# Cross attention: statistic scores and transposed scores issued in turns on different row groups, exponentials by halves

## The chip, the cores and the metric

The kernel runs on one core of a Trainium2 chip. The metric is the device time of one execution in microseconds; lower is better. All times below are microseconds unless ns is written. TensorE is the matmul engine (PE in the rows; PEld are its weight loads), VectorE is DVE, ScalarE is ACT, GpSimd is POOL, and SyncE (SP) issues most of the DMAs.

## The reference, cut to what matters

A two-layer decoder over 16 batches of 256 tokens with 256 channels. Its six stages, in order, are a Mamba block, a cross attention with a mask (cross0), a quantized MLP, a self attention (self1), a cross attention without a mask (cross1), and an attention with a mixture of experts. The change touches the two cross attentions, which share one function of the kernel. Each takes 16 heads of 16 channels and a context of 120 rows for each batch:

```python
q = heads(layernorm(x) @ wq + bq); k = heads(ctx @ wk + bk); v = heads(ctx @ wv + bv)
score = einsum('bhqd,bhkd->bhqk', q, k) / 4          # 256 x 120 for each head
attn = softmax(where(mask, score, -inf))             # cross0; cross1 has no mask
x = x + einsum('bhqk,bhkd->bhqd', attn, v) @ wo + bo
```

## The kernel before, in words

**Two sets of scores.** The softmax subtracts the greatest score of each token and head. The kernel therefore computes the scores twice. The first set, here the *statistic scores* (tokens on the partitions, `scores`, PSUM tile `ps_s` of two banks), is only read by VectorE, which takes the greatest of each 120 (`tops`). These maxima are transposed (`turn_tops`), copied by ScalarE (`take_top`) and moved by eight DMAs into an extra row of the queries (`move_tops`). The second set, here the *transposed scores* (context rows on the partitions, `scores_T`, PSUM tile `ps_t` of four banks), contracts over 17 rows, the 17th of which subtracts the maximum, so that ScalarE can take the exponential straight from PSUM (`exps`, into `prob`). `weigh` multiplies with V, `turn_o`, `normalize_tile`, `turn_ao` and `project` finish the batch, and `add_out` adds it to X.

**Row groups.** A head has 16 channels, and the four heads of a group lie at partitions 0, 32, 64 and 96, so a matmul of one head uses one group of 32 rows of the array. A piece of statistic scores (`STEPS`, four for each batch) has 8 matmuls with 120 columns, on two row groups, 2p and 2p+1. A call of `scores_T` (two for each batch, c = 0 and 1) has 8 matmuls with 256 columns, on all four. Everything is float32, and each such matmul appears as two records in the rows, so a piece or a call has x16. In cross0 each piece begins with four bf16 matmuls that write the mask (L1433) and each call of `scores_T` with four others (L1470).

**The order.** Each engine runs a program written out by hand, with semaphores. TensorE's loop over i works on three batches at once: it finishes batch i-1, does the transposed scores and `weigh` of batch i, the statistic scores of batch i+2, and the queries of batch i+3. The statistic scores have one buffer: a piece waits until VectorE has read the piece before it (`after(pe, top_ready, ...)`). One bank, `ps_f`, carries in turn the transposed maxima, the transposed input, the queries, the transposed attention output and the projection. At i = 14 and 15 there are no statistic scores left, at i = 13 to 15 no queries. In this loop each batch has, in order: `turn_o` tile 0, `scores_T` c=0, `turn_tops`, `turn_o` tile 1, piece 0, `weigh` c=0, piece 1, `turn`, `scores_T` c=1, piece 2, `turn_ao`, `weigh` c=1, `queries`, piece 3, `project`.

**The self attention** in between (L1993 to L2048) has pieces of statistic scores with 256 columns and halves of transposed scores with 256 columns, and issues them row by row in turns on opposite row groups (`both_scores` there). The change does not touch it.

Of the kernel before, what the change touches and what calls it, by code (L numbers as in the profile page):

```python
# [23 lines left out]
P = 128  # L24
# [1007 lines left out]
def cross(nc, A, X, ident, identb, kind, dealt=None, scratch=None, mv=None, ahead=False):  # L1032
# [9 lines left out]
    STEPS = [(p, a) for p in range(2) for a in range(2)]  # L1042
# [3 lines left out]
    with Stage(nc, kind) as st:  # L1046
# [46 lines left out]
        def _(sp):  # L1093
# [15 lines left out]
            def shift_queries(i):  # L1109

                sp.wait_ge(q_ready, i + 1)
                if i >= QB:
                    sp.wait_ge(scoredT, (i - QB + 1) * DC)
                sp.dma_start(q[1][i % QB][0:112, :, :], q[0][i % QB][16:P, :, :]).then_inc(q_moved[i % QB], 16)
# [58 lines left out]
        def _(act):  # L1173
# [42 lines left out]
            def exps(i, c):  # L1216

                act.wait_ge(scoredT, i * DC + c + 1)
                after(act, weighed, (i - 1) * DC + c + 1)
                nc.scalar.activation(prob[c][:, :, :, :].rearrange("p j a n -> p j (a n)"), ps_t[0:NK, :, :],  # L1220
                                     ACT.Exp).then_inc(prob_ready, 1)
# [31 lines left out]
            for i in range(B + 1):  # L1253
# [4 lines left out]
                if i < B:  # L1258
                    take_o(i, 0)
                if i + 3 < B:  # L1260
                    take_xnT(i + 3)
                if i < B:
                    exps(i, 1)
# [8 lines left out]
        def _(dve):  # L1272
# [22 lines left out]
            def take_q(i):  # L1295

                dve.wait_ge(q_ps, i + 1)
                after(dve, scoredT, (i - QB + 1) * DC)
# [60 lines left out]
            for i in range(B + 1):  # L1359
                if i > 0:  # L1360
                    normalize_tile(i - 1, 0)
                    normalize_tile(i - 1, 1)
                if i + 2 < B:
                    for n in range(3):
                        tops(i + 2, n)
                if i + 3 < B:
                    take_q(i + 3)
                if i + 2 < B:
                    tops(i + 2, 3)
# [10 lines left out]
        def _(pe):  # L1380
# [39 lines left out]
            def scores(i, n):  # L1420

                p, a = STEPS[n]
# [13 lines left out]
                for t in range(LT):  # L1436
                    for c in range(DC):
                        for jj in range(2):
                            rows = slice(32 * (2 * p + jj), 32 * (2 * p + jj) + HD)
                            e = 2 * t + c  # L1440
                            mm = nc.tensor.matmul(ps_s[:, jj, e * NK:(e + 1) * NK], q[a][i % QB][rows, c, t * P:(t + 1) * P],  # L1441
                                                  kT[a][rows, c, i * NK:(i + 1) * NK], start=not masked, stop=True,
                                                  skip_group_check=True)
                mm.then_inc(scored, 1)
# [14 lines left out]
            def scores_T(i, c):  # L1459

                pe.wait_ge(top_moved, NTOP * (i + 1))
                if i * DC + c > 0:
                    pe.wait_ge(prob_ready, i * DC + c)
                else:
                    pe.wait_ge(v_taken, B // 2)
                    pe.wait_ge(kT_taken, CHUNKS * DC)
                    pe.wait_ge(zeroed, 2)
                if masked:
                    for j in range(4):
                        nc.tensor.matmul(ps_t[0:NK, j, :], identb[0:NK, 0:NK],  # L1470
                                         maskTb[:, i:i + 1, :].broadcast_to([NK, 2, S]), start=True, stop=False,
                                         skip_group_check=True)
                for a in range(2):
                    for j in range(4):
                        rows = slice(32 * j, 32 * j + HD + 1)
                        mm = nc.tensor.matmul(ps_t[0:NK, j, a * S:(a + 1) * S], kT[a][rows, c, i * NK:(i + 1) * NK],  # L1476
                                              q[a][i % QB][rows, c, :], start=not masked, stop=True, skip_group_check=True)
# [1578 lines left out]
```

## Time and profile before

| | |
|---|---|
| median of 3 runs | 3480.41 (3462.2 to 3494.49) |
| the profiled execution, its own time | 3472.03 |
| its span, first to last instruction | 3469.8 |
| mean granted TensorE clock | 0.90 |
| PE busy | 2919.1 (84% of the span) |
| DVE, ACT, POOL busy | 68%, 48%, 33% |

The profiled execution is 8 below the median. The clock is a share of TensorE's full speed of 2.4 GHz; the other level is 0.5, which is 1.2 GHz. "Busy" of PE covers pipelined records that overlap, so a high share doesn't mean that the array works at its peak.

### The profile page before, as it was taken

What the parts mean: (1) busy time and instruction counts of PE and PEld (TensorE: products, weight loads), DVE (VectorE), ACT (ScalarE), POOL (GpSimd) and SP (SyncE); (2) the same over time, 40 slices, a digit from 0 to 9 for tenths busy, and PEclk for the clock granted to TensorE, in tenths of its full rate; (3) what the DMA queues carried; (4) which work ended last, traced back from release to release, by engine and by line L of the source; (5) the groups of instructions that cost most, each with busy time, mean ns of one, the idle gap of its engine ahead of it and who ended that gap; (6) DMA issues with size and microseconds to landing.
All of it is one profiled execution on the core that took longest, in us unless ns stands there. A gap on an engine that the chain in (4) does not pass through costs nothing. (4 is left out here: it accounts for less than half of the span.)

```text
span 3469.8 us, 60158 instructions
## 1 busy us (share of the span) xinstructions
PE 2919.1 (84%) x21554; PEld 2098.7 (60%) x21563; DVE 2347.0 (68%) x5371; ACT 1664.6 (48%) x3106; POOL 1140.9 (33%) x772
## 2 busy tenths in 40 slices
PE   5888888888779997477589999999889978987997
PEld 3666666666556775244355555555456756876987
DVE  5999999999963444799756666666334435653665
ACT  3666667667642342345324455555434435642332
POOL 2888888888830000000000000000000002234666
PEclk9989999999987998788869999999878988967999
DMA  3212121212110001000110111111011230034553
GB/s 126 98 49 98 49 97 49 97 49 97 49 65 21 16 13 36 18 0 1 36 19 11 21 21 21 21 21 21 6 64 31 52 54 17 1 150 172 187 196 126
DMA packets 59716, 197.31 MB, mean 57 GB/s; under 512 B 12607, under 2 KB 36927, under 8 KB 49511
## 3 DMA queue, kind: packets, MB, share of 16 engines
q1 hardware_dynamic: 54215, 179.91, 16.3%
q0 software_dynamic: 5280, 14.44, 1.1%
q8 instruction: 140, 2.29, 0.3%
q14 instruction: 81, 0.66, 0.1%
HBM read 153.46 MB, written 15.36 MB: 49 GB/s over the span
## 5 line engine op out<-in xcount | busy, mean ns | idle before, releaser
L360 POOL TENSOR_TENSOR mamba_u<-mamba_dtx,mamba_bc 128x1024 f32<-128x1024 f32 x256 | 598.5, 2362 | 144.2 <-PE mamba_ps_y L623 144.1
L446 ACT ACTIVATE mamba_ps_decay<-mamba_dt,mamba_a 128x256 f32<-128x256 f32 x1024 | 426.2, 463 | 218.6 <-DVE mamba_hc L533 153.0
L524 DVE TENSOR_TENSOR_SCAN mamba_ps_decay<-mamba_ps_decay,mamba_u 128x1024 f32<-128x1024 f32 x192 | 439.3, 2288 | 11.1 <-POOL mamba_u L360 11.1
L1778 ACT ACTIVATE self_prob<-self_ps_t 128x1024 f32<-128x1024 f32 x256 | 255.1, 1023 | 199.8 <-DVE self_ps_t L1887 169.5
L2005 PE MATMUL self_ps_s<-self_qk 16*128 16x256 f32 x1968 | 297.3, 422 | 56.4 <-DVE self_top L1876 48.3
L2031 PE MATMUL self_ps_t<-self_qk 20*128 20x256 f32 x2048 | 302.1, 416 | 1.8 <-ACT self_prob L1778 1.8
L1876 DVE CUSTOM_DVE_ANT_0 self_sums<-self_ps_s,self_bias 128x256 f32<-128x256 f32 x492 | 179.3, 421 | 154.6 <-PE self_ps_s L2005 140.8
L1310 DVE TENSOR_REDUCE cross_top<-cross_ps_s 128x8 f32<-128x960 f32 x128 | 148.2, 1158 | 192.7 <-PE cross_ps_s L1441 192.7
L1716 POOL TENSOR_TENSOR self_ao<-self_part 128x512 f32<-128x512 f32 x16 | 20.4, 1277 | 778.2 <-DVE self_part L1904 778.2
L2005 PEld LDWEIGHTS self_ps_s<-self_qk 16*128 16x128 f32 x1968 | 177.9, 195 | 151.9 <-DVE self_top L1876 93.8
L533 DVE TENSOR_TENSOR mamba_hc<-mamba_ps_decay,mamba_bc 128x1024 f32<-128x1024 f32 x192 | 235.1, 1224 | 9.9 <-DVE mamba_ps_decay L524 2.6
L623 PE MATMUL mamba_ps_y<-ident,mamba_hc 128*128 128x128 f32 x1536 | 190.6, 278 | 52.6 <-DVE mamba_hc L533 52.6
L1220 ACT ACTIVATE cross_prob<-cross_ps_t 120x2048 f32<-120x2048 f32 x64 | 120.2, 1878 | 236.4 <-PE cross_ps_t L1476 236.4
L1169 POOL TENSOR_TENSOR X<-X,cross_bo 128x512 f32<-128x512 f32 x32 | 40.2, 1266 | 527.8 <-ACT cross_xn L1199 423.7
L623 PEld LDWEIGHTS mamba_ps_y<-ident,mamba_hc 128*128 128x128 f32 x1536 | 172.4, 142 | 62.1 <-DVE mamba_hc L533 61.5
L1869 DVE TENSOR_REDUCE self_top<-self_ps_s 128x4 f32<-128x1024 f32 x123 | 150.5, 1224 | 84.5 <-PE self_ps_s L2005 84.5
L2031 PEld LDWEIGHTS self_ps_t<-self_qk 20*128 20x128 f32 x2048 | 181.3, 192 | 9.2 <-ACT self_prob L1778 5.6
L1441 PE MATMUL cross_ps_s<-cross_kT,cross_q 16*128 16x120 f32 x2048 | 164.1, 304 | 9.5 <-DVE cross_top L1310 5.5
L1441 PEld LDWEIGHTS cross_ps_s<-cross_kT,cross_q 16*128 16x128 f32 x2048 | 141.2, 207 | 42.2 <-issue 20.8
L524 DVE TENSOR_TENSOR_SCAN mamba_u<-mamba_ps_decay,mamba_u 128x1024 f32<-128x1024 f32 x64 | 146.3, 2286 | 21.7 <-POOL mamba_u L360 20.6
L2873 PE MATMUL experts_ps_h<-experts_yT,dealt 128*128 128x128 f32 x1248 | 150.1, 279 | 8.1 <-ACT X L2803 7.3
L2873 PEld LDWEIGHTS experts_ps_h<-experts_yT,dealt 128*128 128x128 f32 x1248 | 146.4, 195 | 16.5 <-ACT X L2803 11.9
(423 smaller groups left out, 6351.2 us busy)
## 6 DMA issues: line engine op xcount, KB each, us to landing
mamba_bc<-mamba_rows SPq DMA_DIRECT2D x32, 2048.0 KB, 9.5
dealt<-in_moe_w_dram SPq DMA_DIRECT2D x39, 1024.0 KB
self_qk<-self_stage SPq DMA_DIRECT2D x128, 96.0 KB, 3.8
cross_q<-cross_q SPq DMA_DIRECT2D x32, 224.0 KB, 3.0
experts_got<-rows SPq DMA_DIRECT2D x39, 128.5 KB, 2.3
X<-in_x_dram SPq DMA_DIRECT2D x4, 1024.0 KB, 8.7
cross_q<-cross_topT SPq DMA_DIRECT2D x256, 2.0 KB
scratch<-X SPq DMA_DIRECT2D x16, 256.0 KB, 6.8
```

The lines of the kernel that those rows point to most:

```text
L360: nc.gpsimd.tensor_tensor(u[:, g % NU, :, :], dtx[k][:, m:m + 1, :].broadcast_to([P, Q, N]), bc[k][:, Q * q:Q * (q + 1), :], ALU.mult).the ...
L446: ins = nc.scalar.activation(decay_of(g)[:, s, :], dt[k][:, m, :], ACT.Exp, scale=a[:, m, Q * q + s:Q * q + s + 1])
L524: nc.vector.tensor_tensor_scan(flat(h_of(g)), flat(decay_of(g)[:, :, :]), flat(u[:, g % NU, :, :]), 0.0, ALU.mult, ALU.add).then_inc(h_rea ...
L533: nc.vector.tensor_tensor(hc_of(g), h_of(g), bc[k][:, NS + Q * q:NS + Q * (q + 1), :], ALU.mult).then_inc(hc_dve, 1)
L623: mm = nc.tensor.matmul(ps_y[:, r, :], hc_of(g)[:, j, r * P:(r + 1) * P], ident[:, :], start=False, stop=(q == QG - 1 and j == Q - 1), is_ ...
L1441: mm = nc.tensor.matmul(ps_s[:, jj, e * NK:(e + 1) * NK], q[a][i % QB][rows, c, t * P:(t + 1) * P], kT[a][rows, c, i * NK:(i + 1) * NK], s ...
L1778: nc.scalar.activation(prob[n % RING][:, 2 - 2 * e:4 - 2 * e, :, :].rearrange("p j a n -> p j (a n)"), ps_t[1 - e][:, :, :], ACT.Exp).then ...
L1869: nc.vector.tensor_reduce(top[i % 2][:, :, e:e + 2].rearrange("p t j -> p j t"), banks[:, :, :].rearrange("p j (t k) -> p j t k", t=LT), AX.X,
L1876: ins = nc.vector.tensor_tensor_reduce(out=sums[:, n % 2, jj * LT + t, :], in0=banks[:, jj, t * S:(t + 1) * S], in1=bias[:, t, :], scale=1 ...
L2005: mm = nc.tensor.matmul(banks[:, jj, t * S:(t + 1) * S], qk[a][i % RING][at:at + K_SCORE, 0, c, t * P:(t + 1) * P], qk[a][i % RING][at:at ...
L2031: mm = nc.tensor.matmul(ps_t[1 - e][:, j % 2, a * S:(a + 1) * S], qk[a][i % RING][at:at + K_FULL, 1 + s, c, kc * P:(kc + 1) * P], qk[a][i ...
L2873: mm = nc.tensor.matmul(ps_h[k][:, f * P:(f + 1) * P], w1[p][:, c, at:at + P], yT[:, c * P:(c + 1) * P], start=(c == 0), stop=(c == DC - 1))
```

## The change

The order of the pieces becomes (a outer, p inner), so that pieces 0 and 2 use row groups 0 and 1, and pieces 1 and 3 use row groups 2 and 3. The transposed scores are cut into four halves (`HALVES`): c = 0 with heads j = 2, 3, then c = 0 with j = 0, 1, then the same for c = 1. Half k always lies on the two row groups that piece k doesn't use. TensorE issues one matmul of the half, then two of the piece, four times over (`both_scores`). The order of the other steps changes with it: `weigh` c=0 moves behind all four mixed groups, next to `turn_ao` and `weigh` c=1; `turn` and `queries` move ahead. ScalarE takes the exponential of a half at a time, VectorE takes its maxima and the two `normalize_tile` in turns. Counts in waits change to match; no matmul, DMA or buffer is added.

```diff
-    STEPS = [(p, a) for p in range(2) for a in range(2)]
+    STEPS = [(p, a) for a in range(2) for p in range(2)]
+    HALVES = [(c, h) for c in range(DC) for h in (1, 0)]
+    NH2 = len(HALVES)
...
-            def exps(i, c):
-                act.wait_ge(scoredT, i * DC + c + 1)
+            def exps(i, k):
+                c, h = HALVES[k]
+                act.wait_ge(scoredT, i * NH2 + k + 1)
                 after(act, weighed, (i - 1) * DC + c + 1)
-                nc.scalar.activation(prob[c][:, :, :, :].rearrange("p j a n -> p j (a n)"), ps_t[0:NK, :, :],
-                                     ACT.Exp).then_inc(prob_ready, 1)
+                nc.scalar.activation(prob[c][:, 2 * h:2 * h + 2, :, :].rearrange("p j a n -> p j (a n)"),
+                                     ps_t[0:NK, 2 * h:2 * h + 2, :], ACT.Exp).then_inc(prob_ready, 1)
...
                 if i + 1 < B:
                     take_top(i + 1)
                 if i < B:
-                    take_o(i, 0)
+                    exps(i, 1)
                 if i + 3 < B:
                     take_xnT(i + 3)
                 if i < B:
-                    exps(i, 1)
+                    exps(i, 2)
+                    exps(i, 3)
+                    take_o(i, 0)
...
             for i in range(B + 1):
-                if i > 0:
-                    normalize_tile(i - 1, 0)
-                    normalize_tile(i - 1, 1)
-                if i + 2 < B:
-                    for n in range(3):
+                for n in range(len(STEPS)):
+                    if i + 3 < B and n == 3:
+                        take_q(i + 3)
+                    if i + 2 < B:
                         tops(i + 2, n)
-                if i + 3 < B:
-                    take_q(i + 3)
-                if i + 2 < B:
-                    tops(i + 2, 3)
+                    if i > 0 and n < LT:
+                        normalize_tile(i - 1, n)
...
+            def scores_part(i, n, e):
+                (p, a), t, c = STEPS[n], e // DC, e % DC
+                for jj in range(2):
+                    rows = slice(32 * (2 * p + jj), 32 * (2 * p + jj) + HD)
+                    mm = nc.tensor.matmul(ps_s[:, jj, e * NK:(e + 1) * NK], q[a][i % QB][rows, c, t * P:(t + 1) * P],
...
+            def scores_T_wait(i, k):
+                c, h = HALVES[k]
+                pe.wait_ge(top_moved, NTOP * (i + 1))
...
+                else:
+                    pe.wait_ge(prob_ready, i * NH2 + k - 1)
+                if masked:
+                    for j in (2 * h, 2 * h + 1):
...
+            def scores_T_part(i, k, e):
+                (c, h), a, j = HALVES[k], e // 2, 2 * HALVES[k][1] + e % 2
+                rows = slice(32 * j, 32 * j + HD + 1)
...
+            def both_scores(i, n):
+                more, here = i + 2 < B, i < B
+                if more:
+                    scores_wait(i + 2, n)
+                if here:
+                    scores_T_wait(i, n)
+                for e in range(4):
+                    if here:
+                        scores_T_part(i, n, e)
+                    if more:
+                        scores_part(i + 2, n, e)
...
             def weigh(i, c):
-                pe.wait_ge(prob_ready, i * DC + c + 1)
+                pe.wait_ge(prob_ready, i * NH2 + 2 * c + 2)
...
             def turn_ao(i):
                 pe.wait_ge(ao_ready, (i + 1) * LT)
                 if i + 4 < B:
-                    pe.wait_ge(xnT_ready, i + 5)
+                    pe.wait_ge(q_ready, i + 5)
...
             for i in range(B + 1):
+                both_scores(i, 0)
                 if i > 0:
                     turn_o(i - 1, 0)
-                if i < B:
-                    scores_T(i, 0)
                 if i + 1 < B:
                     turn_tops(i + 1)
-                if i > 0:
-                    turn_o(i - 1, 1)
-                if i + 2 < B:
-                    scores(i + 2, 0)
-                if i < B:
-                    weigh(i, 0)
-                if i + 2 < B:
-                    scores(i + 2, 1)
+                both_scores(i, 1)
                 if i + 3 < B:
                     pe.wait_ge(topT_ready, i + 2)
                     turn(i + 3)
+                if i > 0:
+                    turn_o(i - 1, 1)
+                both_scores(i, 2)
+                if i + 3 < B:
+                    queries(i + 3)
+                both_scores(i, 3)
                 if i < B:
-                    scores_T(i, 1)
-                if i + 2 < B:
-                    scores(i + 2, 2)
+                    weigh(i, 0)
                 if i > 0:
                     turn_ao(i - 1)
                 if i < B:
                     weigh(i, 1)
-                if i + 3 < B:
-                    if i > 0:
-                        pe.wait_ge(aoT_ready, i)
-                    queries(i + 3)
-                if i + 2 < B:
-                    scores(i + 2, 3)
                 if i > 0:
                     project(i - 1)
```

## Rows read from the trace of the kernel before

**Rows 1.** The page, the span in 40 slices: granted TensorE clock in tenths.

```profile
PEclk9989999999987998788869999999878988967999
```

**Rows 2.** Busy PE, PEld, DVE, ACT, POOL; clock, DMA: cross0, cross1, self1.

```profile
1119.73:1323.70 203.97, 201.09 (x2038) 144.86 (x2037) 95.60 (x253) 79.22 (x97) 12.67 (x10) 1.00 0.05 15
2621.16:2808.90 187.74, 181.25 (x1774) 131.28 (x1773) 86.95 (x210) 78.66 (x97) 12.66 (x10) 0.89 0.21 42
1980.00:2400.00 420.00, 392.52 (x4346) 242.32 (x4348) 287.84 (x1001) 218.24 (x284) 12.78 (x10) 1.00 0.12 19
```

**Rows 3.** Timeline of VectorE in cross1: `add_out` of batches 0 and 1.

```profile
2621.16 0.69 DVE L1336 TENSOR_TENSOR X<-X,cross_ps_f 128x512 f32<-128x512 f32 x1 [0.78 <-PE cross_ps_f L1526]
...
2636.66 0.69 DVE L1336 TENSOR_TENSOR X<-X,cross_ps_f 128x512 f32<-128x512 f32 x1 [0.77 <-PE cross_ps_f L1526]
```

**Rows 4.** Timeline of TensorE in cross1, part of one batch (start, us, what).

```profile
2621.48 1.14 PE L1476 MATMUL cross_ps_t<-cross_q,cross_kT 17*120 17x256 f32 x16
2622.55 0.33 PE L1457 MATMUL cross_ps_f<-ident,cross_top 128*128 128x128 f32 x1
2622.83 0.63 PE L1503 MATMUL cross_ps_o<-ident,cross_o 128*128 128x128 f32 x4
2623.39 1.15 PE L1441 MATMUL cross_ps_s<-cross_kT,cross_q 16*128 16x120 f32 x16
...
2625.80 1.15 PE L1441 MATMUL cross_ps_s<-cross_kT,cross_q 16*128 16x120 f32 x16
2626.89 0.66 PE L1407 MATMUL cross_ps_f<-ident,cross_xn 128*128 128x128 f32 x4
2627.47 1.14 PE L1476 MATMUL cross_ps_t<-cross_q,cross_kT 17*120 17x256 f32 x16
2628.45 1.05 PE L1441 MATMUL cross_ps_s<-cross_kT,cross_q 16*128 16x120 f32 x16
2629.43 0.66 PE L1515 MATMUL cross_ps_f<-ident,cross_ao 128*128 128x128 f32 x4
```

**Rows 5.** Timeline of TensorE in cross0, parts of one batch.

```profile
1194.12 1.03 PE L1470 MATMUL cross_ps_t<-cross_maskTb,identb 120*120 120x512 bf16 x4
1195.08 1.14 PE L1476 MATMUL cross_ps_t<-cross_q,cross_kT 17*120 17x256 f32 x16
...
1205.97 1.07 PE L1491 MATMUL cross_ps_o<-cross_prob,cross_V 120*32 120x256 f32 x16
1206.97 1.99 PE L1416 MATMUL cross_ps_f<-cross_xnT,cross_wq 128*128 128x256 f32 x8
1208.80 0.57 PE L1433 MATMUL cross_ps_s<-cross_maskb,identb 128*128 128x240 bf16 x4
1209.31 1.15 PE L1441 MATMUL cross_ps_s<-cross_kT,cross_q 16*128 16x120 f32 x16
1210.39 1.99 PE L1526 MATMUL cross_ps_f<-cross_wo,cross_aoT 128*128 128x256 f32 x8
1212.22 0.60 PE L1503 MATMUL cross_ps_o<-ident,cross_o 128*128 128x128 f32 x4
```

**Rows 6.** Timeline of TensorE in self1: one mixed group and the step behind it.

```profile
2011.90 0.48 PE L2005 MATMUL self_ps_s<-self_qk 16*128 16x256 f32 x2
2011.92 0.48 PE L2031 MATMUL self_ps_t<-self_qk 20*128 20x256 f32 x2
...
2012.98 0.39 PE L2060 MATMUL self_ps_f<-ident,self_top 128*32 128x128 f32 x2
```

**Rows 7.** Timelines of ScalarE and VectorE in cross1: an exponential and a maximum.

```profile
2622.69 1.88 ACT L1220 ACTIVATE cross_prob<-cross_ps_t 120x2048 f32<-120x2048 f32 x1 [6.34 <-PE cross_ps_t L1476]
...
2624.59 1.16 DVE L1310 TENSOR_REDUCE cross_top<-cross_ps_s 128x8 f32<-128x960 f32 x1 [0.16 <-PE cross_ps_s L1441]
```

**Rows 8.** The page's costliest groups: exponentials of self1, of half the width.

```profile
L1778 ACT ACTIVATE self_prob<-self_ps_t 128x1024 f32<-128x1024 f32 x256 | 255.1, 1023 | 199.8 <-DVE self_ps_t L1887 169.5
```

**Rows 9.** Timeline of TensorE in cross1 at i = 15: `weigh` c=0.

```profile
2837.40 1.07 PE L1491 MATMUL cross_ps_o<-cross_prob,cross_V 120*32 120x256 f32 x16 [1.16 <-ACT cross_prob L1220]
```

More of the change, by code:

```diff
@@ L1112, in shift_queries @@
                 if i >= QB:
-                    sp.wait_ge(scoredT, (i - QB + 1) * DC)
+                    sp.wait_ge(scoredT, (i - QB + 1) * NH2)
                 sp.dma_start(q[1][i % QB][0:112, :, :], q[0][i % QB][16:P, :, :]).then_inc(q_moved[i % QB], 16)
@@ L1297, in take_q @@
                 dve.wait_ge(q_ps, i + 1)
-                after(dve, scoredT, (i - QB + 1) * DC)
+                after(dve, scoredT, (i - QB + 1) * NH2)
                 for c in range(DC):
@@ L1418, in queries, with scores_wait @@
                 mm.then_inc(q_ps, 1)
-            def scores(i, n):
-                p, a = STEPS[n]
+            def scores_wait(i, n):
                 if n == 0:
@@ L1435, in scores @@
                                              start=(t == 0), stop=False, skip_group_check=True)
[L1436 to L1443, printed above, removed]
@@ L1444, in scores @@
-                mm.then_inc(scored, 1)
+            def scores_part(i, n, e):
[3 more added lines that the diff above has]
+                    mm = nc.tensor.matmul(ps_s[:, jj, e * NK:(e + 1) * NK], q[a][i % QB][rows, c, t * P:(t + 1) * P],
+                                          kT[a][rows, c, i * NK:(i + 1) * NK], start=not masked, stop=True,
+                                          skip_group_check=True)
+                if e == LT * DC - 1:
+                    mm.then_inc(scored, 1)
@@ new lines, in scores @@
+            def scores(i, n):
+                scores_wait(i, n)
+                for e in range(LT * DC):
+                    scores_part(i, n, e)
+            def scores_T_wait(i, k):
+                c, h = HALVES[k]
+                pe.wait_ge(top_moved, NTOP * (i + 1))
+                if i == 0 and k < 2:
+                    pe.wait_ge(v_taken, B // 2)
+                    pe.wait_ge(kT_taken, CHUNKS * DC)
+                    pe.wait_ge(zeroed, 2)
+                else:
+                    pe.wait_ge(prob_ready, i * NH2 + k - 1)
+                if masked:
+                    for j in (2 * h, 2 * h + 1):
+                        nc.tensor.matmul(ps_t[0:NK, j, :], identb[0:NK, 0:NK],
+                                         maskTb[:, i:i + 1, :].broadcast_to([NK, 2, S]), start=True, stop=False,
+                                         skip_group_check=True)
@@ new lines, in scores_T_part @@
+            def scores_T_part(i, k, e):
+                (c, h), a, j = HALVES[k], e // 2, 2 * HALVES[k][1] + e % 2
+                rows = slice(32 * j, 32 * j + HD + 1)
+                mm = nc.tensor.matmul(ps_t[0:NK, j, a * S:(a + 1) * S], kT[a][rows, c, i * NK:(i + 1) * NK],
+                                      q[a][i % QB][rows, c, :], start=not masked, stop=True, skip_group_check=True)
+                if e == 3:
+                    mm.then_inc(scoredT, 1)
+            def both_scores(i, n):
[9 more added lines that the diff above has]
+                        scores_part(i + 2, n, e)
@@ L1457, in turn_tops @@
                 nc.tensor.transpose(ps_f[:, 0:P], top[i % 2][:, :], ident[:, :]).then_inc(top_turned, 1)
[L1459 to L1477, printed above, removed]
-                mm.then_inc(scoredT, 1)
             def weigh(i, c):
-                pe.wait_ge(prob_ready, i * DC + c + 1)
+                pe.wait_ge(prob_ready, i * NH2 + 2 * c + 2)
                 if c:
```

2 lines of the change are left out of this document (removed).

## The prediction

> **What bounds the kernel now.** I read the page first. The two cross attentions are separate stages, some 370 and 320 us long, so the change can only move those. Then I took the busy times of a steady stretch of each [rows 2]. A stretch goes from the `add_out` of batch 0 to that of batch 11, which is 11 periods. In cross0 PE is busy in 201.09 of 203.97 us and a period is 203.97 / 11 = 18.54 us. In cross1 it is busy in 181.25 of 187.74 us, a mean period of 17.07 us. VectorE has less than half of either, ScalarE 42% at most, DMA a share of 0.21 at most. So the order and packing of TensorE's work sets the time. In cross1 a period at the full clock is 2636.66 - 2621.16 = 15.50 us [rows 3]. The difference to 17.07 us comes with a granted clock of 0.89 in that stretch, against 1.00 in cross0 and in self1 [rows 2]. It costs 187.74 - 11 x 15.50 = 17.2 us.
>
> Next I read the timeline of TensorE, start to start. Those differences are what a step takes from the engine; the durations overlap. In cross1 a call of `scores_T` takes 1.07 us (2621.48 to 2622.55), or 0.98 us with a piece straight behind it. A piece takes 2626.89 - 2625.80 = 1.09 us [rows 4]. Piece 2, straight behind a call, takes 0.98 us. In each a part of the array is idle. A piece uses two of the four row groups.
>
> **The mixed group, the term that decides.** It holds one piece (16 records on two row groups) and half a call (8 records on the other two). Its lower bound is the longer of its two parts, and that is the piece alone, 1.09 us. Half a call on two row groups is as long as a whole call on four if each group works through its own records one after the other, so 1.07 us. The nearest row is self1's group: 8 records of statistic scores and 8 of transposed ones on opposite row groups, 2011.90 to 2012.98, so 1.08 us [rows 6]. There the second kind starts 0.02 us behind the first, so opposite row groups do run together across the two kinds. Its matmuls are all 256 columns wide, while here 120 stand beside 256. The numbers balance: two 120-column matmuls on each row group for each 256-column one. The upper bound is no overlap at all. A group straight behind another saved 0.1 us (0.98 against 1.07 and 1.09), and the step behind both saves about as much again, so one behind the other they take 1.09 + 1.07 - 0.2 = 1.96 us, an estimate. I take 1.10 us, next to self1's row. Before, the same work cost 1.09 + 1.07 / 2 = 1.63 us.
>
> **A period of cross1 after.** Work on TensorE: four mixed groups 4.40; two `turn_o` at 0.56 (2622.83 to 2623.39), 1.12; `turn_tops` 0.28; `turn` 0.58 [rows 4]; two `weigh` at 1.00; `queries` and `project` at 1.83 each [rows 5]; `turn_ao`, the same shape as `turn`, 0.58. The sum is 12.62 us.
>
> Added waits. Statistic scores have one buffer. From the start of a piece to the start of its maxima is 2624.59 - 2623.39 = 1.20 us, and the maxima take 1.16 us [rows 4, 7]. So one piece starts 2.41 us after the last at the earliest, and before it did so, from 2623.39 to 2625.80 [rows 4]. Between mixed groups 0 and 1 stand only 1.10 + 0.56 + 0.28 = 1.94 us of work, which leaves 0.47 us idle. Between 1 and 2 stand 1.10 + 0.58 + 0.56 = 2.24 us, 0.17 us idle. Between 2 and 3 `queries` covers it. Queued on TensorE behind each of these waits is the half call too, so ScalarE's exponential of that half starts later, and so does the next step on the one bank `ps_f`. Nobody waits for either before `weigh`, which is four groups away. `take_q` then stands between maxima 2 and 3 on VectorE as before. At the end, `weigh` c=1 needs `take_o(i, 0)`, which ScalarE now does behind the exponentials of all four halves. The fourth follows mixed group 3 by about 1.1 us and takes 1.02 us, and `weigh` c=0 and `turn_ao` cover 1.58 of what is then about 1.8 us. I put 0.2 us idle there. Total 12.62 + 0.47 + 0.17 + 0.20 = 13.46 us, so 2.04 us less than 15.50.
>
> **A period of cross0 after.** The mask matmuls are the same number, and all stand behind the same wait. Before, they took 4 x 0.51 us (1208.80 to 1209.31) and 2 x 0.96 us (1194.12 to 1195.08) [rows 5], 3.96 us. I keep that, as halves cost half. `turn_o` beside a mask matmul is a little shorter, so I take 17.3 us, 1.2 us less than 18.54. Less is gained than in cross1 because there the waits already were hidden by masks.
>
> **What else moves.** Exponentials: one instruction of 2048 columns took 1.88 us [rows 7], and self1's of 1024 take 1.023 us [rows 8]. So 4 x 1.02 - 2 x 1.88 = 0.3 us more ScalarE for each batch, hidden: ScalarE then has 78.66 / 11 + 0.3 = 7.5 of 13.5 us [rows 2]. SP: the eight DMAs of `move_tops` start when `take_top` is done, after mixed group 0. The half of the next batch needs them ten us later. `shift_queries` is released by `take_q`, now about 5 us ahead of the next piece 0. Nothing else is queued ahead on SP but what was. `project` loses its wait for `take_q` and `turn_ao` gets it; `take_q` has then long been done. All of this costs nothing; if a DMA did land late it would show ahead of mixed group 0. Not covered: i = 14 and 15 have no pieces. There four halves at 1.07 us replace two calls, 2.1 us more. But before, TensorE waited 1.16 us for the exponential ahead of `weigh` c=0 [rows 9], and about as long at c=1, which halves hide. I take that as even. At i = 0 there is no `turn_o`, so some 0.8 us less is gained in each stage.
>
> **The sum.** 13 iterations of each stage (i = 0 to 12) have all steps: 13 x (2.04 + 1.2) = 42 us, less 1.6 for i = 0, makes 40 us. i = 13 has no `queries` to cover a wait and I count it as nothing.
>
> **The clock.** Cross1 lost 17.2 us in 11 periods to the half clock. Self1, which packs its scores as the new order does, held 1.00 over 420 us, and cross0, with more full-width matmuls in each period, held it too [rows 2]. The new cross1 does the same work in less time, which brings it nearer to those two, but with more short waits. I take half of the loss back, 8 us, with 0 and 20 as ends, and leave cross0 at 1.00. So 40 + 8 = 48 us: 3472 - 48 = **3424 us**, against the profiled execution's own 3472.03, which is 8 us below the median.
>
> **Rivals.** (1) *Long passes hold back short ones*, the case on the slower side. Records on different row groups may only start and end in the order of the program. No row shows unequal lengths side by side. Each of the eight steps of a row group with 120 columns would then last as long as one of 256 columns, and a call has four such steps in 1.07 us. So eight of them take 2 x 1.07 - 0.2 = 1.94 us, next to the bound of 1.96 without any overlap. A period of cross1 gets 4 x 0.84 = 3.4 us longer than my 13.46, so 16.8 us, and cross0's 20.7 us. Together 26 x (3.4 - 1.62) = +46 us, and no clock is given back: 3518 us. The point from which it decides is a mixed group of about 1.10 + 40 / (26 x 4) = 1.48 us. Against it: self1's quads, and the second records there which don't hold back the first ones of the next head [rows 6].
>
> The Trainium skill, "TensorE: Matmul & The Clock Gate", Part 3, "The mechanism", states just this rule: matmuls start and end in program order, only weight loads are pulled ahead. By it this rival's mixed group holds, and the sum is 3518; by self1's row it is 3424. Self1's row has equal lengths and so agrees with both.
>
> (2) *Half of the overlap is lost*: a mixed group of 1.3 us, as TensorE stands at a busy row group with matmuls for a free one behind it. The price is 26 x 4 x 0.2 = 21 us: 3445 us, or 3453 without the clock's share. (3) *The clock falls in cross0*. Its idle share grows from almost nothing to 0.8 us in each period. If it fell to cross1's 0.89, cross0 would lose some 17 us, so 3441 us. The page's slices show clocks of 0.7 to 0.9 at several places in both stages [rows 1], so it isn't far. (4) *The clock in cross1 comes back whole*, and the waits are shorter: 40 + 20 + 10 = 70 us, 3402 us.
>
> **How the numbers follow.** The forecast with its neighbourhood (3405 to 3435) 0.50, rival 4 0.12, rivals 2 and 3 together, down to a gain that can't be measured, 0.26, rival 1 0.12. The runs of before spread by 32 us, so less than 1% (35 us) can hardly be told from no change. Faster by over 1% is the forecast, rival 4 and a small part of rivals 2 and 3: 0.65. Within 1%: 0.24. Slower by over 1%: 0.11. The range leaves out most of rival 1 and the far end of rival 4: 3388 to 3480.
>
> **What would show it.** Right: in cross1 a mixed group of L1476's and L1441's successors lasts 1.1 us, a period at full clock 13.3 to 13.6 us, in cross0 17.1 to 17.5 us; TensorE waits for `cross_top` twice in each period, 0.5 and 0.2 us; exponentials of about 1.02 us; a clock in cross1 above 0.89. Wrong: mixed groups of 1.3 us or over; waits for `cross_prob` or for the DMA of `cross_topT` that grow; a clock in cross0 under 1.00 in the steady stretch.

## The result and the profile after

The changed kernel takes 3435.1 us (median of 4 runs, 3426.85 to 3441.85), the kernel before, timed beside it, 3487.01 (4 runs). The ratio is 0.9881, with a 95% interval of 0.9845 to 0.9918. So it is faster by 1.2%, and the forecast of 3424 is 11 us too low. The profiled execution took 3439.06 us with a span of 3436.9, so 33 us less than the profiled one of before (3472.03, span 3469.8).

First the windows, in the form of [rows 2]: busy PE, PEld, DVE, ACT, POOL, then clock, DMA share, GB/s. The stretches are cross0's 11 periods, cross0's iteration i = 13 (from the `add_out` of batch 11 to that of batch 12), all of self1 from its first to its last TensorE record, cross1's 11 periods, and cross1's i = 13.

```profile
1117.62:1309.57 191.95, 179.38 (x2037) 130.31 (x2036) 95.85 (x253) 81.26 (x119) 13.72 (x11) 1.00 0.06 16
1309.57:1329.44 19.87, 17.19 (x174) 11.27 (x173) 7.84 (x22) 6.06 (x8) 0.00 (x0) 0.83 0.01 2
1699.79:2516.96 817.17, 748.74 (x7328) 455.27 (x7328) 495.51 (x1751) 370.40 (x478) 20.39 (x16) 0.89 0.12 18
2622.32:2774.85 152.53, 139.98 (x1775) 104.44 (x1776) 85.87 (x210) 81.25 (x119) 13.68 (x11) 1.00 0.27 54
2774.85:2790.84 15.99, 13.32 (x151) 9.01 (x153) 6.93 (x18) 6.06 (x8) 0.00 (x0) 0.79 0.28 46
```

The same view of the kernel before, for the three stretches that [rows 2] doesn't have: i = 13 of cross0, all of self1, i = 13 of cross1.

```profile
1323.76:1340.03 16.27, 16.01 (x175) 11.20 (x174) 7.81 (x23) 5.72 (x6) 0.00 (x0) 1.00 0.01 2
1713.97:2511.10 797.13, 726.43 (x7327) 445.79 (x7328) 495.29 (x1751) 369.87 (x478) 20.43 (x16) 0.93 0.12 18
2808.87:2821.72 12.85, 12.27 (x151) 8.96 (x150) 7.03 (x18) 5.71 (x6) 0.00 (x0) 1.00 0.46 75
```

TensorE's counts in each pair of rows agree but for a few records, so the work on TensorE is the same and only its length differs. With [rows 2] the difference of the two spans, -32.9 us, falls apart like this:

| part | before | after | difference |
|---|---|---|---|
| cross0, 11 periods | 203.97 | 191.95 | -12.0 |
| cross1, 11 periods | 187.74 | 152.53 | -35.2 |
| self1, which the change doesn't touch | 797.13 | 817.17 | +20.0 |
| everything else | | | -5.7 |

The 35.2 us of cross1 are two things. A period at full clock went from 15.50 [rows 3] to 13.87 us, which is 11 x 1.63 = 17.9. The other 17.3 us are the clock, 0.89 before and 1.00 now.

Next, the timeline of TensorE over one period of cross1 (start, duration, what; in brackets the idle time ahead of it and what ended it).

```profile
2663.81 0.47 PE L1475 MATMUL cross_ps_t<-cross_q,cross_kT 17*120 17x256 f32 x1
2663.82 0.37 PE L1443 MATMUL cross_ps_s<-cross_kT,cross_q 16*128 16x120 f32 x2
...
2664.90 0.66 PE L1529 MATMUL cross_ps_o<-ident,cross_o 128*128 128x128 f32 x4
2665.39 0.27 PE L1504 MATMUL cross_ps_f<-ident,cross_top 128*128 128x128 f32 x1
2666.29 0.47 PE L1475 MATMUL cross_ps_t<-cross_q,cross_kT 17*120 17x256 f32 x1 [0.62 <-DVE cross_top L1315]
...
2668.77 0.47 PE L1475 MATMUL cross_ps_t<-cross_q,cross_kT 17*120 17x256 f32 x1 [0.30 <-DVE cross_top L1315]
...
2669.86 1.99 PE L1418 MATMUL cross_ps_f<-cross_xnT,cross_wq 128*128 128x256 f32 x8
2671.78 0.47 PE L1475 MATMUL cross_ps_t<-cross_q,cross_kT 17*120 17x256 f32 x1
...
2672.87 1.07 PE L1517 MATMUL cross_ps_o<-cross_prob,cross_V 120*32 120x256 f32 x16
2673.87 0.66 PE L1541 MATMUL cross_ps_f<-ident,cross_ao 128*128 128x128 f32 x4
2674.75 1.07 PE L1517 MATMUL cross_ps_o<-cross_prob,cross_V 120*32 120x256 f32 x16 [0.22 <-ACT cross_o L1230]
2675.75 1.99 PE L1550 MATMUL cross_ps_f<-cross_wo,cross_aoT 128*128 128x256 f32 x8
2677.68 0.47 PE L1475 MATMUL cross_ps_t<-cross_q,cross_kT 17*120 17x256 f32 x1
```

Read it start to start, as [rows 4] were read. A mixed group takes 2664.90 - 2663.81 = 1.09 us, where the same piece and half a call took 1.63. From group 0 to group 1 are 2.48 us, and from 1 to 2 again 2.48: both wait for the maxima. The first matmul of the piece starts 0.01 us behind the first of the half. `weigh` c=1 waits for ScalarE. (The idle times in brackets are those of the profile. Counted from start to start, as the prediction and the expectations below do, the three waits are 0.62, 0.41 and 0.30 us.) The period is 2677.68 - 2663.81 = 13.87 us.

The waits of TensorE in cross1's 11 periods: us in total, times, longest.

```profile
PE cross_ps_t L1475 <- DVE cross_top L1315: 10.1, 22, 0.6
PE cross_ps_o L1517 <- ACT cross_o L1230: 2.5, 11, 0.2
```

The maxima that answer to those of [rows 7], on VectorE, start 2665.07 - 2663.81 = 1.26 us behind their group:

```profile
2665.07 1.16 DVE L1315 TENSOR_REDUCE cross_top<-cross_ps_s 128x8 f32<-128x960 f32 x1 [0.47 <-PE cross_ps_s L1443]
```

Of the page, the row of clocks that answers to [rows 1], and the exponentials, now of 1024 columns at 1024 ns.

```profile
PEclk9989999999977998788779999999678989968999
...
L1223 ACT ACTIVATE cross_prob<-cross_ps_t 120x1024 f32<-120x1024 f32 x128 | 130.9, 1024 | 267.7 <-PE cross_ps_t L1475 267.7
```

### The profile page after: what moved, and what is told of

It reads as the page before. It is cut to its first block and busy times, and to the rows that moved or that the text cites. A ratio compares the mean times of both kernels' runs of the same rounds, so it can differ in the third digit from the quotient of the medians.

```text
span 3436.9 us, 60308 instructions
## 1 busy us (share of the span) xinstructions
PE 2871.8 (84%) x21562; PEld 2064.8 (60%) x21563; DVE 2347.2 (68%) x5371; ACT 1673.8 (49%) x3170; POOL 1140.5 (33%) x772
## 5 line engine op out<-in xcount | busy, mean ns | idle before, releaser
L2045 PE MATMUL self_ps_t<-self_qk 20*128 20x256 f32 x2048 | 315.2, 436 | 0.8 <-ACT self_prob L1792 0.8
L1223 ACT ACTIVATE cross_prob<-cross_ps_t 120x1024 f32<-120x1024 f32 x128 | 130.9, 1024 | 267.7 <-PE cross_ps_t L1475 267.7
L2045 PEld LDWEIGHTS self_ps_t<-self_qk 20*128 20x128 f32 x2048 | 188.4, 202 | 11.3 <-ACT self_prob L1792 5.7
L1475 PE MATMUL cross_ps_t<-cross_q,cross_kT 17*120 17x256 f32 x1024 | 152.0, 415 | 16.2 <-DVE cross_top L1315 14.9
```

The costliest lines, as they stand in the source:

```text
L2045: mm = nc.tensor.matmul(ps_t[1 - e][:, j % 2, a * S:(a + 1) * S], qk[a][i % RING][at:at + K_FULL, 1 + s, c, kc * P:(kc + 1) * P], qk[a][i ...
```

## The experiments

### Both kernels again

The changed kernel and the kernel before, as they are. A stage that the change doesn't touch had become 20 us longer, so the question was whether that repeats.

> The changed kernel once more, for a narrower interval and a second profile. Theory: 1.2% faster than before, 3435 against 3487 us at first. The trace of the change splits that into 15 us in cross0, 33 us in cross1 (18 us of it shorter periods, 17 us a clock that stayed at 1.00), and minus 16 us in the stages between, which have no edit and a lower clock. If those 16 us are chance, this profile shows the stretch from the last add_out of cross0 to the first of cross1 back near 1244 us; if the change causes them, it stays near 1260 us. Rival to the clock theory for cross1: its 1.00 was chance; then this profile has a lower clock there.

> The kernel before once more, for a second profile. If the order of before causes the half clock in cross1, the steady stretch of 11 periods again takes some 187 us at a clock near 0.89. If it was chance, the stretch is nearer to 171 us, 11 periods of 15.50 us.

The changed kernel: ratio 0.9887 (0.9859 to 0.9915), median 3438.84 us. Its stretches repeat to 0.1 us: cross0 191.97, self1 817.12, cross1 152.54 at clock 1.00, and 1260.12 us from the last `add_out` of cross0 to the first of cross1. The kernel before took 3468.51 us, with 1246.24 us in that stretch. Self1 and cross1's 11 periods of this second look at it:

```profile
1705.51:2507.25 801.74, 732.25 (x7328) 448.12 (x7328) 495.29 (x1751) 370.11 (x478) 20.40 (x16) 0.92 0.12 18
2613.98:2805.41 191.43, 184.46 (x1773) 133.81 (x1772) 86.93 (x209) 78.53 (x97) 12.66 (x10) 0.88 0.20 42
```

So the low clock in the old cross1 (0.88 and 0.89) belongs to that kernel, and so far the longer self1 (817 against 797 and 802) seems to belong to the change.

The executions of a kernel without any edit differ too. On one chip, 20 executions of the kernel before took 3455.04 to 3501.69 us, the fastest with a mean clock of 0.905 and the slowest with 0.889. A profile shows one of them. The profiled ones of the kernel before, 3472.03 and 3468.51 us, are both under the medians of 3487.01 and 3480.09.

### Is it the row groups or the turns?

**The half whole, then the piece whole.** The row groups stay opposite, only the turns go.

```diff
                 for e in range(4):
                     if here:
                         scores_T_part(i, n, e)
+                for e in range(4):
                     if more:
                         scores_part(i + 2, n, e)
```

> All as in the change, but the half call is issued whole and the piece whole behind it, not in turns. Theory A: TensorE looks some way ahead but stops at a matmul whose row group is busy, so taking turns is what gives the overlap. The piece starts only when the half's last two matmuls are under way, a mixed group takes about 1.5 us, and the kernel is 26 x 4 x 0.4 = 42 us slower than the change, as slow as before. Theory B: each row group has its own queue, and the order of issue doesn't matter: a mixed group stays at 1.09 us and the time at 3435 us.

**The turns kept, the row groups the same.** Half k now lies on the row groups that piece k uses too.

```diff
-    HALVES = [(c, h) for c in range(DC) for h in (1, 0)]
+    HALVES = [(c, h) for c in range(DC) for h in (0, 1)]
```

> The halves are taken in the other order, so that each half lies on the same two row groups as the piece beside it. All else is as in the change: its order of steps, its halves, its waits. Theory: the overlap of opposite row groups is the whole gain. Then a mixed group takes 1.96 us, a period of cross1 13.87 + 4 x 0.87 = 17.3 us, and the kernel is 26 x 4 x 0.87 = 90 us slower than the change, 1.4% slower than before. Rival: the gain comes from the new order of steps and the halved exponentials; then this stays within 20 us of the change.

Without the turns: ratio 0.9869 (0.9818 to 0.9920), median 3424.15 us, not to be told from the change. The timeline of TensorE in cross1, one group and the step behind it:

```profile
2701.36 0.48 PE L1475 MATMUL cross_ps_t<-cross_q,cross_kT 17*120 17x256 f32 x2 [0.67 <-DVE cross_top L1315]
2701.39 0.48 PE L1443 MATMUL cross_ps_s<-cross_kT,cross_q 16*128 16x120 f32 x4
...
2702.10 0.38 PE L1475 MATMUL cross_ps_t<-cross_q,cross_kT 17*120 17x256 f32 x2
2702.15 0.39 PE L1443 MATMUL cross_ps_s<-cross_kT,cross_q 16*128 16x120 f32 x4
2702.47 0.66 PE L1409 MATMUL cross_ps_f<-ident,cross_xn 128*128 128x128 f32 x4
```

In the program all matmuls of the half stand ahead of the piece's first. Yet that first one starts at 2701.39, 0.03 us behind the half's first and 0.71 us ahead of the half's last two. The group takes 2702.47 - 2701.36 = 1.11 us. So TensorE did not need the turns (theory B's time; the 1.5 us of theory A did not come): with the other row groups free it went past the matmuls that were still waiting for theirs. The turns are worth 0.02 us a group, and 0.17 us a period: at full clock a period is 17.63 in cross0 and 14.04 in cross1, against 17.45 and 13.87. Its window of cross1, 11 periods:

```profile
2594.97:2755.09 160.12, 145.74 (x1775) 109.14 (x1777) 85.98 (x210) 81.41 (x119) 13.71 (x11) 0.97 0.26 52
```

Ten of these periods last 14.04 us, and one 19.69. The 0.97 is that one period at a low clock, in one profile, so it doesn't show that the turns keep the clock up.

This also bears on the rule of the Trainium skill ("TensorE: Matmul & The Clock Gate", Part 3, "The mechanism") that matmuls start and end in program order. For the starts of matmuls on different row groups these rows differ from it, and the measurement decides.

On the same row groups: ratio 1.0422 (1.0380 to 1.0464), median 3628.79 us. The timeline of TensorE in cross0, from the first record of a group to the step behind it:

```profile
1164.83 0.47 PE L1475 MATMUL cross_ps_t<-cross_q,cross_kT 17*120 17x256 f32 x1
1164.84 0.48 PE L1443 MATMUL cross_ps_s<-cross_kT,cross_q 16*128 16x120 f32 x2
...
1166.86 0.85 PE L1517 MATMUL cross_ps_o<-cross_prob,cross_V 120*32 120x256 f32 x12
```

And its windows, cross0 and cross1, 11 periods each:

```profile
1127.93:1370.89 242.96, 232.12 (x2037) 179.19 (x2036) 95.95 (x253) 81.39 (x119) 13.69 (x11) 0.95 0.04 12
2722.27:2976.46 254.19, 246.10 (x1773) 194.93 (x1774) 86.80 (x210) 82.37 (x119) 13.53 (x11) 0.72 0.16 33
```

A group takes 2.03 us, near the 1.96 that was worked out for no overlap at all. So the overlap comes from which row groups the two kinds use. The rival is refuted: without the overlap the new order and the halves are slower than the kernel before, with a shortest period in cross1 of 17.50 us against 15.50. The total was missed: some 90 us over the change were expected and 0.0535 x 3480 = 186 came. The groups are as expected, since 17.50 in cross1 makes 11 x (17.50 - 13.87) = 40 us. The other 62 of its 101.7 us came with a clock of 0.72. In cross0 the clock is 0.95, where the change has 1.00. The number of TensorE's records is the same as in the packed stretch.

### One stage at a time

Each of these kernels calls the changed function for one stage and the old one for the other. The diff is of the first, which has the change in cross0 alone: `cross_before` is the old function, and the line is the call for cross1. The second does the same at the call for cross0.

```diff
-                cross(nc, A, X, ident, identb, kind, dealt, scratch, mv_next)
+                cross_before(nc, A, X, ident, identb, kind, dealt, scratch, mv_next)
```

> The change in cross0 alone; cross1 runs as before. From the traces: cross0 gives 15 us (11 periods at 17.45 instead of 18.54 us, and the start), cross1 nothing, so 0.4% faster. Rival: the change in cross0 lowers the clock of the MLP and the self attention behind it and takes those 16 us back; then this kernel is no faster than before, and its stretch from the last add_out of cross0 to the first of cross1 is near 1260 us instead of 1244.

> The change in cross1 alone; cross0 runs as before. From the traces: 33 us faster, about 1.0%; 18 us of that from the 1.63 us shorter period (15.50 to 13.87) and 17 us from the clock at 1.00 in the steady stretch. If the clock is chance, the gain is 18 us, 0.5%, and the clock of the steady stretch is under 1.00.

The change in cross0 alone: ratio 0.9979 (0.9954 to 1.0003), in cross1 alone 0.9913 (0.9879 to 0.9947). Together they make 1.1%, which is the change's. The windows of the first, cross0 and cross1:

```profile
1112.87:1304.86 191.99, 179.39 (x2037) 130.32 (x2035) 95.79 (x254) 81.24 (x119) 13.71 (x11) 1.00 0.06 16
2617.87:2804.24 186.37, 178.14 (x1773) 129.81 (x1772) 86.88 (x209) 78.42 (x97) 12.68 (x10) 0.91 0.21 43
```

Those of the second, cross0, self1 and cross1:

```profile
1113.05:1317.09 204.04, 201.16 (x2038) 144.91 (x2037) 95.61 (x254) 79.21 (x97) 12.69 (x10) 1.00 0.05 15
1705.99:2517.81 811.82, 742.86 (x7328) 452.18 (x7328) 495.27 (x1751) 370.35 (x478) 20.41 (x16) 0.90 0.12 18
2621.25:2774.50 153.25, 140.07 (x1775) 104.48 (x1776) 85.86 (x210) 81.27 (x119) 13.71 (x11) 1.00 0.27 54
```

The clock of cross1 goes with cross1's own order. It is 0.91 with the old one behind a changed cross0, and 1.00 with the new one behind an old cross0. Cross0 gives its 12 us in the profile (203.97 to 191.99). By the medians the gain is 0.2%, 7 us, and its interval holds both 12 us and nothing. Self1 is the surprise. In the first kernel it takes 812.00 us and the stretch from cross0 to cross1 1260.55 us, as the rival said. But it takes 811.82 us in the second kernel too, where everything ahead of it is the code of before. So its extra length doesn't need the edit in cross0. The second kernel gained the 0.9% that was expected, with the clock at 1.00.

### Filling the waits

After the change TensorE idles between mixed groups 0 and 1 (0.62 us), 1 and 2 (0.30) and ahead of `weigh` c=1 (0.22). **The first filling** puts `weigh` c=1 of the batch before into the first gap and shifts `turn_o`, with ScalarE and VectorE in the same order.

```diff
                 both_scores(i, 0)
-                if i > 0:
-                    turn_o(i - 1, 0)
                 if i + 1 < B:
                     turn_tops(i + 1)
+                if i > 0:
+                    weigh(i - 1, 1)
                 both_scores(i, 1)
...
                 if i > 0:
-                    turn_o(i - 1, 1)
+                    turn_o(i - 1, 0)
                 both_scores(i, 2)
+                if i > 0:
+                    turn_o(i - 1, 1)
```

> The change plus another order of steps, so that the waits for the maxima are covered: weigh c=1 of batch i-1 stands between mixed groups 0 and 1 of iteration i, turn_o tile 0 between 1 and 2, tile 1 between 2 and 3. The change idles 0.62 + 0.41 us for the maxima and 0.30 us for take_o in each period. Theory: those waits are now what is lost. The gap between groups 0 and 1 fills but for some 0.1 us, the wait ahead of weigh c=1 goes, the gap between 1 and 2 stays at 0.4 us. A period gets 0.8 us shorter (13.1 us in cross1), 26 x 0.8 = 21 us, 0.6% faster than the change. Rival: the delayed weigh pushes take_o and the normalizations behind the maxima on VectorE and the waits come back at turn_o or turn_ao; then no gain.

**The second** is the first with the piece's two matmuls ahead of the half's one in each turn, so that the maxima can start earlier.

```diff
                 for e in range(4):
-                    if here:
-                        scores_T_part(i, n, e)
                     if more:
                         scores_part(i + 2, n, e)
+                    if here:
+                        scores_T_part(i, n, e)
```

> e5_fill with the two matmuls of the piece issued ahead of the one of the half in each turn. In the change the maxima started 1.26 us after the mixed group, against 1.20 us after a piece alone. Theory: those 0.06 us come from the half's matmul being first, twice in each period where TensorE waits for the maxima, so 26 x 0.12 = 3 us at most, not to be told from e5_fill by the time, but by the period in the trace. Rival: the exponential then starts later and nothing is gained.

First: ratio 0.9863 (0.9822 to 0.9903), not to be told from the change, where 0.6% more was expected; cross0 190.4, cross1 151.27 us, periods 17.31 and 13.72. Second: 0.9859 (0.9825 to 0.9894), also not to be told from it, periods 17.36 and 13.78. (One execution of the first, at 9783 us, stands apart from its others and is left out of the ratio.) The waits for the maxima between groups 0 and 1 and the one at `weigh` are gone, but the timeline of the first shows where the time went: `project`, right behind `turn_ao`, now waits for ScalarE's copy.

```profile
2688.08 0.66 PE L1541 MATMUL cross_ps_f<-ident,cross_ao 128*128 128x128 f32 x4
2689.43 1.99 PE L1550 MATMUL cross_ps_f<-cross_wo,cross_aoT 128*128 128x256 f32 x8 [0.69 <-ACT cross_aoT L1237]
```

That is a wait traded for another, 0.15 us a period gained of 0.8 removed. With the piece first in each turn a period is 0.06 us longer, not shorter.

**The third** is the first with `weigh` c=0 between `turn_ao` and `project`, and ScalarE's copy of the attention output (`take_aoT`) ahead of its copy of o (`take_o`).

```diff
-                if i < B:
-                    weigh(i, 0)
                 if i > 0:
                     turn_ao(i - 1)
+                if i < B:
+                    weigh(i, 0)
```

> e5_fill took away 0.62 us of the wait for the maxima and the 0.30 us ahead of weigh c=1, but its period fell by 0.15 us only (13.72 in cross1), as project now waited 0.69 us for take_aoT, with nothing between turn_ao and project. Here turn_ao stands ahead of weigh c=0, and ScalarE does take_aoT ahead of take_o. Theory: weigh c=0 (1.0 us) covers the way over ScalarE but for 0.25 us, so a period of 13.3 us in cross1 and 16.9 in cross0; 26 x 0.55 = 14 us faster than the change in the stages themselves. Rival: turn_ao now waits for take_q, which ends only as mixed group 3 does, and the time stays at e5_fill's.

Ratio 0.9816 (0.9784 to 0.9849), median 3417.92 us: faster than the kernel before. It was not timed beside the change. Its interval lies under the change's second one (0.9859 to 0.9915) and touches the first (0.9845 to 0.9918), so that it beats the change is likely by the times and plain in the periods. Its windows, cross0 and cross1:

```profile
1113.08:1296.18 183.10, 178.89 (x2037) 129.66 (x2036) 95.84 (x254) 80.52 (x119) 13.62 (x11) 1.00 0.06 16
2592.12:2738.15 146.03, 139.72 (x1771) 103.65 (x1771) 85.87 (x210) 80.53 (x119) 13.64 (x11) 1.00 0.28 56
```

And the timeline of TensorE in cross1 from one group 0 on: `weigh` fills the first gap, 0.30 us stay ahead of group 2.

```profile
2659.68 0.47 PE L1476 MATMUL cross_ps_t<-cross_q,cross_kT 17*120 17x256 f32 x1
...
2660.77 0.33 PE L1505 MATMUL cross_ps_f<-ident,cross_top 128*128 128x128 f32 x1
2661.03 1.07 PE L1518 MATMUL cross_ps_o<-cross_prob,cross_V 120*32 120x256 f32 x16
2662.16 0.47 PE L1476 MATMUL cross_ps_t<-cross_q,cross_kT 17*120 17x256 f32 x1
...
2664.64 0.47 PE L1476 MATMUL cross_ps_t<-cross_q,cross_kT 17*120 17x256 f32 x1 [0.30 <-DVE cross_top L1316]
...
2666.22 1.89 PE L1419 MATMUL cross_ps_f<-cross_xnT,cross_wq 128*128 128x256 f32 x8
2668.04 0.47 PE L1476 MATMUL cross_ps_t<-cross_q,cross_kT 17*120 17x256 f32 x1
```

Periods of 16.64 in cross0 and 13.06 us in cross1 (16.9 and 13.3 were expected). One period of cross1 lasts 15.19 us, with a wait of 2.06 us for the DMA that moves the queries (`cross_q<-cross_q`). The kernel without turns has one such wait in cross1 too, the changed kernel none; what delays the transfer was not looked into. Of the 25 us between its ratio and the change's, 191.95 - 183.10 + 152.53 - 146.03 = 15.4 stand in these two stretches. In its profile self1 is 18 us shorter than in the change's (799.04), and the next runs show that self1 moves as much without an edit in the cross attentions.

### What lengthens self1

If the moment at which self1 starts, or what TensorE did before it, sets its clock, then a pause ahead of it should move its length in either kernel. These kernels have a stage of 3, 6 and 3 memsets on VectorE ahead of self1, in the changed kernel twice and in the kernel before.

```diff
+                pause(nc, "pause", 3)
                 self_attention(nc, A, X, ident)
```

> The change, with three dependent memsets of 1024 elements on VectorE as a stage of their own ahead of the self attention, a pause of some 3 us. Nothing in the self attention is changed. In the change self1 lasted 817 us, in before 797 and 802, at a lower granted clock. Theory: how much clock self1 loses depends on when it starts; then its length here moves by 5 us or more, up or down, for 3 us of pause. Rival: something in the changed cross0 costs self1 its clock wherever it starts; then it lasts 812 to 817 us again.

> As e8_pause with six memsets, some 6 us. A second start of self1 in the changed kernel. Theory: a length of its own again, anywhere between 790 and 820 us. Rival: 812 to 817 us.

> The kernel before with the pause of e8_pause. Theory: self1, 797 and 802 us in before without the pause, moves by 5 us or more. Rival: it stays at 797 to 802 us, and the kernel is slower than before by the pause alone, 3 to 5 us.

Three memsets in the changed kernel: ratio 0.9845 (0.9807 to 0.9884), median 3430.84 us, self1 814.04. Six: 3433.51 us in its one run, self1 802.81. Three in the kernel before: ratio 1.0001 (0.9978 to 1.0024), median 3483.42 us. Self1 of that kernel:

```profile
1709.85:2524.23 814.38, 746.66 (x7328) 455.91 (x7328) 495.44 (x1751) 370.14 (x478) 20.38 (x16) 0.90 0.12 18
```

With a short pause self1 took 814 us in the kernel before, where it had taken 797 and 802. So self1 of some 815 us isn't tied to the change. That the pause made it longer is not shown. There is one profile of that kernel, an execution of 3488.33 us, above its median, and the times with and without the pause agree (ratio 1.0001, at most 1.0024, which is 8 us). Over all profiles of this case self1 took 791 us (the half whole, then the piece whole) to 823 us (the same row groups), with the same instructions, at clocks of 0.93 to 0.88. Nor was it one moment of start: 1699.11 gave 791 and 1699.79 gave 817. The idea that a pause sets it in a known direction fell as well, since 3 and 6 memsets in the same kernel gave 814 and 803. How much of this differs between kernels and how much between executions of one kernel stays open, as all but two of the kernels have one profile each, and so does what makes the clock fall.

## Why the prediction was right or wrong

**What bounds it** held. TensorE's order and packing set the time. In the changed kernel no wait of TensorE for a DMA shows in the 11 periods of either stage, and ScalarE is waited for only at `weigh` c=1.

**The mixed group** was right: 1.10 us predicted, 1.09 measured. Self1's row [rows 6] was the right neighbour although its lengths are equal. Rival 1, with 1.94, is refuted by this 1.09, and its condition, starts in the order of the program, by the kernel without turns. A group is that long only where the row groups are the same (2.03). Rival 2, at 1.3, is refuted by the same 1.09.

**The period of cross1** came out at 13.87 where 13.46 was predicted, and this is the first step that missed: the waits were put too small, and two steps were priced from the other stage. From group to group stand 2.48 us twice, not 2.41, because the maxima start 1.26 and not 1.20 us behind the group (0.14 together). `queries` takes 2671.78 - 2669.86 = 1.92 and `project` 2677.68 - 2675.75 = 1.93 instead of 1.83 each (0.19). For `queries` this is no effect of the change: the 1.83 came from cross0 [rows 5], and the trace of before has 2633.53 - 2631.61 = 1.92 us for `queries` in cross1, where a piece follows without a mask.

```profile
2631.61 1.99 PE L1416 MATMUL cross_ps_f<-cross_xnT,cross_wq 128*128 128x256 f32 x8
2633.53 1.15 PE L1441 MATMUL cross_ps_s<-cross_kT,cross_q 16*128 16x120 f32 x16
```

At `weigh` c=1, `turn_ao` with the wait behind it takes 2674.75 - 2673.87 = 0.88, where 0.58 and 0.20 were counted (0.10). The two waits for `cross_top` and the one for `cross_o` were named beforehand, at 0.47, 0.17 and 0.20 us; they measured 0.62, 0.41 and 0.30. In 11 periods the gain was 17.9 instead of 22.4 us.

**Cross0** went to 191.95 / 11 = 17.45, against 17.3 predicted: 12.0 instead of 13.6 us.

**i = 13** was counted as nothing. In the profiled pair it took 3.6 us more in cross0 and 3.1 in cross1, but with a granted clock of 0.83 and 0.79 where it was 1.00. In cross0 the kernel without turns has this iteration at a clock of 1.00 and takes 17.24 us, so about 1 us of the 3.6 is the waits that nothing covers, and the rest goes with the clock. A fall of the clock sits in the last iterations of the kernel before as well, one or two later (in cross0 i = 14 has 0.78), and its second profile has 0.79 in cross1's i = 13. From i = 13 to the end of the stage the difference is 52.52 - 53.18 = -0.7 us in cross0 and 45.61 - 43.74 = +1.9 in cross1 in the first pair of profiles, and +1.4 and +0.7 in the second. So to count i = 13 to 15 as even missed by little.

**The clock in cross1** was the term that was mis-sized most. Half of the loss, 8 us, was taken back in the sum; the whole 17.3 us came back. Rival 4 had the clock right and the shorter waits wrong. That it goes with cross1's own code is shown by the kernels: all eight profiles with the turns and opposite row groups in cross1 have 1.00 in this stretch, the four with the old order 0.88 to 0.91. That the row groups matter to it is shown by the kernel with the same row groups, which differs from the change in nothing else and has 0.72, in one profile. Why is open. The share of time in which TensorE is busy doesn't decide it alone: that is 97% in the old cross1, at 0.89, and 99% in the old cross0, at 1.00. Rival 3, a fall in cross0's steady stretch, did not happen (1.00).

**Self1** was left out of the sum, as its code is the same. In the profiled pair it is 20.0 us longer, and that is why these two executions differ by 33 us only; without it the cross attentions and the rest gave 53. It was a fault to treat an untouched stage as a constant. But how much of the 20 us belongs to the change isn't shown, as said above.

**The total.** By the medians the change gained 52 us at first and 41 us the second time, on both sides of the 48 that were forecast. The 11 us between 3424 and 3435.1 come from the start: the sum began at one execution of 3472, and the median beside the change was 3487.01, from which the same gain gives 3439. The nearness is in part luck. The 11 periods of both stages gave 30 us where 13 of them were to give 40, and the clock 17 where 8 was put in.

## What to carry to other kernels

Before packing two kinds of small matmuls, ask which row groups each uses. Opposite ones ran side by side here, in turns and in blocks, with 120 columns beside 256 and equal work on each row group (1.09 and 1.11 us against 2.03). When packing shortens the work, recount each gap against the single buffer that it waits for, and fill it with a step whose own follower isn't next in line: in cross1 the same fill gained 0.15 us a period with `project` right behind `turn_ao`, and 0.81 with `weigh` between them and ScalarE's copy moved ahead. Take the cost of a step from the same stage and the same neighbours. And before a gain or loss is put down to an edit, compare a stage that it doesn't touch, and more than one execution of each kernel. Here such a stage moved by as much as the edit in cross1 gained at the full clock.

## What the hardware showed that was not expected

- Matmuls on free row groups went ahead of earlier ones on busy ones: 0.03 us behind the first, 0.71 us ahead of the last of the other kind.
- The same matmuls in cross1 got a granted clock of 1.00 in turns on opposite row groups, 0.88 to 0.91 in the old order and 0.72 on the same row groups, so in cross1 the change of packing counted twice. In cross0 the old order had 1.00 and the same row groups 0.95.
- Self1, with the same instructions, took 791 to 823 us in the profiles of this case, and executions of one unchanged kernel on one chip differed by 47 us. The cause of its clock is open.
- `queries`, the same matmuls, takes 1.92 us from start to start in cross1 and 1.83 in cross0, before and after the change. In cross1 score matmuls of one head each follow it, in cross0 the bf16 mask matmuls. In the third filling, behind `turn_o`, it takes 2668.04 - 2666.22 = 1.82 in cross1. What costs the 0.1 us was not tried alone.
